# First sweep of a graph kernel: SyncE, not GpSimd, waits for the gathered rows and reports them

## The chip, the cores and the metric

One core of one Trainium2 chip runs the whole program. The metric is the device time of one execution in microseconds (us), median over runs.

## The reference, cut to what matters

A graph of 12,500 nodes (64 features) and 200,000 edges sorted by destination goes through two layers. The first is an attention layer with four heads; the second takes means over neighbours.

```python
h = jnp.maximum(_layernorm(x), 0.0)
# layer 0
x_l, x_r = (h @ W_l + b_l), (h @ W_r + b_r)          # (n, 4 heads, 64)
m = leaky_relu(x_l[src] + x_r[dst] + (ea @ W_e), 0.2)
alpha = einsum('ehf,hf->eh', m, att)                 # a score per edge and head
...                                                  # softmax over the edges of each dst
out = segment_sum(x_l[src] * alpha[..., None], dst).mean(heads) + bias
x = x + relu(batchnorm(out))
# layer 1
h = jnp.maximum(_layernorm(x), 0.0)
x = x + segment_sum(h[src], dst) / deg @ w_l.T + h @ w_r.T + b
```

## The kernel before

The edges are cut into tiles of 128. 200,000 edges make 1563 source tiles (`NT`; 1564 with one of padding, `NG3`). The work goes by 1664 slots (`NS`), one tile each: a tile whose edges end in two blocks of destination nodes stands in two slots, so slots outnumber tiles by about 100. Four slots or four tiles are a quad here: 391 quads of tiles are gathered, 416 quads of slots are worked through, and a slot quad near the end needs tiles gathered some 25 quads earlier in the count.

The program makes three sweeps over the edges with barriers between them. The first makes the scores, the second (after the maxima of the softmax) the sums of the first layer, the third the sums of the second layer. The change is about the first sweep (lines 564 to 709); the other two keep their work.

In the first sweep each engine has its own stream, and semaphores alone tie them:

- GpSimd (`gather_sources`, L586) gathers, a tile at a time, the 128 source rows of `hD` into a ring `HT` of 128 tiles. This stream is written out 1564 times, with no loop. Before each quad it takes one `hf`: six are given at the start, and ScalarE gives one with each slot quad that it begins to copy, so GpSimd is at most six quads ahead by the index. After each eighth gather it waits for the landing of the two quads just issued and adds 1 to `landed` for each (L590).
- SyncE (`load_edges`) loads the edge rows (L574, 16 loads between two table loads), eight slot quads deep in a ring `ZR`; each slot's address comes from a table read from DRAM every 16 slots (L529). Every fourth quad it also loads destination indices for 16 slots, spread over all partitions (L507), after a wait `mf` for VectorE, which must have finished with the half buffer used three quads before (L692).
- ScalarE (`keep_turned`) waits for `landed` to reach the number that a table holds for this slot quad, copies four rows of tiles out of the ring (L634), copies transposed rows for TensorE (L642), and stores each finished quad to `zD` (L657). Every fourth quad it reads 16 offsets from DRAM into registers (L646).
- TensorE (`score_products`) transposes (L603) and multiplies (L616, L617); VectorE (`scores`) weighs and sums (L679, L682) and makes the one-hot matrices (L553).

The loops of SyncE, TensorE, ScalarE and VectorE take 64 slots (16 quads) per turn, 26 turns. The third sweep's gathers (L1535) already work as the first sweep's do after the change: SyncE waits for each quad's semaphore `g1[q]` (L1512) and reports it in `landed3`.

Of the kernel before, what the change touches and what calls it, by code (L numbers as in the profile page):

```python
# [7 lines left out]
NS = 1664  # L8
# [7 lines left out]
NG3 = (NT + 3) // 4 * 4  # L16
# [4 lines left out]
def build(nc, x, src_t, dst_t, dfirst, ea, w_l, b_l, w_r, b_r, w_e, rep, bias, v_l, v_r, cst, trow, out):  # L21
# [4 lines left out]
    ALU, ACT, AX = mybir.AluOpType, mybir.ActivationFunctionType, mybir.AxisListType  # L26
    ds = bass.ds
    V, A, P, Q, S = nc.vector, nc.scalar, nc.tensor, nc.gpsimd, nc.sync
# [92 lines left out]
    class Flow:  # L121
# [12 lines left out]
        def close(self):  # L134
            if self.n:
                self.eng.wait_ge(self.s, self.n).then_inc(self.s, -self.n)
            self.n, self.eng = 0, None

    def take1(eng, sem):
        eng.wait_ge(sem, 1).then_inc(sem, -1)  # L140
# [8 lines left out]
    def dsem():  # L149
        nsem[0] += 1  # L150
        return Tick(f"d{nsem[0]}")
# [335 lines left out]
    def sems(name, n):  # L487
        return [nc.alloc_semaphore(f"{name}{i}") for i in range(n)]

    def flows(name, n):  # L490
        return [Flow(f"{name}{i}") for i in range(n)]

    NQ = G // 4
    hs, landed = sems("hs", 16), nc.alloc_semaphore("landed")
    es, st, mr, mb, mf = flows("es", 8), flows("st", 8), flows("mr", 4), flows("mb", 2), flows("mf", 2)
    gf, t_rdy, zo_rdy, oh_rdy, m_rdy, free1, wt_rdy, fin, hf, hc = flows("p1_", 10)


    S.sem_inc(hf.s, 6)
    for q in st:  # L500
        S.sem_inc(q.s, 16)
    S.sem_inc(mf[1].s, 1)
# [29 lines left out]
    def ahead(eng, ap):  # L532

        eng.lower_ap(ap)
        return ap
# [25 lines left out]
    close(mb[0])  # L561
    def load_edges():

        with S.Fori(0, NS // 64) as i:
            et = Table(S, tabD[1:2, :], i, "e", NT * 128 - 128, 64)
            for j in range(64):
                half = j // 16
                if j % 16 == 8:
                    mf[(half + 1) % 2].take(S)
                    load_rel_turned(ds(i * 4 + half + 1, 1), (half + 1) % 2)  # L570
                if j % 4 == 0:
                    st[(j // 4) % 8].take(S, 16)
                    S.sem_inc(gf.s, 1)
                S.dma_start(zring[:, j % 32, 1, :], ea[ds(et(j), 128), :]).then_inc(es[(j // 4) % 8].s, 16)  # L574
            close(*st, *mf)

    def gather_sources():

        for t in range(NG3):
            q = t // 4  # L580
            if t == 256:
                dAI.wait(Q)
            if t % 4 == 0:
                hf.take(Q)
            at_src = first_src[:, t:t + 1] if t < 256 else more_src[:, t - 256:t - 255]
            Q.indirect_dma_start(HT[:, (t % G) * F:(t % G) * F + F], None, hD, bass.IndirectOffsetOnAxis(at_src, 0)  # L586
                                 ).then_inc(hs[q % 16], 16)
            if t % 8 == 7 or t == NG3 - 1:
                for done in range(q - t % 8 // 4, q + 1):
                    Q.wait_ge(hs[done % 16], 64 * (done // 16 + 1)).then_inc(landed, 1)  # L590
        close(hf)

    def score_products():

# [31 lines left out]

    def keep_turned():

        needs = [A.alloc_register(f"na{q}") for q in range(16)]
        offs = [A.alloc_register(f"ha{j}") for j in range(16)]  # L630

        def source_row(reg, slot):
            at_row = A.snap(reg, min_val=0, max_val=(G - 1) * F)
            return A.copy(zring[:, slot % 32, 0, :], HT[:, ds(at_row, F)])  # L634

        def some(i, last):
            n = 15 if last else 16
            A.load(needs[0:n], needD[0:1, ds(i * 16 + NQ1 + 16, n)])
            for p in range(32):
                q = p // 2  # L640
                t_rdy.take(A)
                A.copy(zo1[:, p % 2, :], PS[:, p % 2, 0:256]).then_inc(zo_rdy.s, 1)  # L642
                if not (last and q == 15):
                    if p % 8 == 0:
                        n = 12 if last and q == 12 else 16
                        A.load(offs[0:n], ringD[0:1, ds(i * 64 + 4 * q + 16, n)])  # L646
                    if p % 2 == 0:
                        gf.take(A)
                        A.wait_ge(landed, A.snap(needs[q], min_val=1, max_val=NG3 // 4))
                    for k in (2 * (p % 2), 2 * (p % 2) + 1):  # L650
                        ins = source_row(offs[4 * (q % 4) + k], 4 * q + 4 + k)
                        if k == 0:
                            ins.then_inc(hf.s, 1)
                        if k == 3:
                            ins.then_inc(hc.s, 1)
                if p % 2 == 1:
                    A.dma_start(zD[ds(i * 16 + q, 1), :, :].rearrange("a p c -> (a p) c"),  # L657
                                zring[:, 4 * (q % 8):4 * (q % 8) + 4, :, :].rearrange("p s t f -> p (s t f)")
                                ).then_inc(st[q % 8].s, 16)
            close(t_rdy, gf)  # L660

        A.load(offs[0:4], ringD[0:1, 12:16])
        gf.take(A)
        A.wait_ge(landed, 1)
        for k in range(4):
            ins = source_row(offs[k], k)
            if k == 0:
                ins.then_inc(hf.s, 1)
        ins.then_inc(hc.s, 1)
        close(gf)  # L670
        with A.Fori(0, NS // 64 - 1) as i:
            some(i, False)
        some(NS // 64 - 1, True)
# [199 lines left out]
    for s in range(12):  # L873
        k = onehot2(s)
# [273 lines left out]
    for b in range(NB + 3):  # L1148
        if b < NB:
            g, u = b // GB, b % GB  # L1150
# [21 lines left out]
            k = b % 2  # L1172
# [11 lines left out]
        if 1 <= b <= NB:  # L1184
            c = b - 1
            g, u = c // GB, c % GB
            k, yg = c % 4, PS[:, 6 + g % 2, 0:GB * F]
# [10 lines left out]
        if b >= 3 and (b - 3) % GB == GB - 1:  # L1198
            g = (b - 3) // GB
            V.wait_ge(sp.s, at["mul", b - 3])  # L1200
            yg, n = PS[:, 6 + g % 2, 0:GB * F].rearrange("p (b f) -> p b f", f=F), GB - (g == NG - 1)
# [9 lines left out]
    sa.wait(V)  # L1211
    W3 = lmS.rearrange("p (w t) f -> p w t f", t=2)
    sg.on(Q.memset(lmS, 0.0))
    g1 = sems("g1", 16)
    assert [q.num for q in g1] == list(range(g1[0].num, g1[0].num + 16))
    for k in (0, 8):
        Q.inc_swdge_sem(g1[k:k + 8], [64] * 8, mode="add")
    gf, o3_rdy, go3, oh_free, seen = flows("p3_", 5)
    i3 = flows("i3_", 4)
    landed3, flushed, placed = (nc.alloc_semaphore(n) for n in ("landed3", "flushed", "placed"))  # L1220
# [209 lines left out]
    RING, ONES, BANKS = 128, 8, 7  # L1430
# [57 lines left out]
    for g in range(13):  # L1488
        p, n = 4 * g, min(4, NB // 2 - 4 * g)
# [51 lines left out]
            some(RING)  # L1541
        some(NG3 % RING)

    gate = [P.alloc_register(f"gt{q}") for q in range(16)]
    SUMP = PS.rearrange("p k c -> p (k c)")

    def sums3():

        with P.Fori(0, NS // 64) as i:
            row = Table(P, rows_of, i, "sl", (RING - 1) * 192, 64)  # L1550
            to = Table(P, sums_at, i, "pb", (BANKS - 1) * 512 + 192, 64)
            P.load(gate[0:8], need_at[0:1, ds(i * 8, 8)])
            P.load(gate[8:16], spill_at[0:1, ds(i * 8, 8)])
            for j in range(64):
                if j % 8 == 0:
                    P.wait_ge(flushed, P.snap(gate[8 + j // 8], min_val=1, max_val=50 - BANKS))
                rows, sums = ahead(P, ring3[:, ds(row(j), 192)]), ahead(P, SUMP[:, ds(to(j), 192)])
                if j % 4 == 0:
                    o3_rdy.take(P)
                if j % 8 == 0:  # L1560
                    P.wait_ge(landed3, P.snap(gate[j // 8], min_val=1, max_val=NG3 // 4))
                ins = P.matmul(sums, oh3[:, (j // 4) % ONES, j % 4, :], rows, start=False, stop=False,  # L1562
                               skip_group_check=True)
                if j % 4 == 0:
                    ins.then_inc(placed, 1)
                if j % 4 == 1:
                    ins.then_inc(gf.s, 1)
                if j % 4 == 3:
                    ins.then_inc(oh_free.s, 1)
            close(o3_rdy)  # L1570
# [8 lines left out]
                                ).then_inc(o3_rdy.s, 1)  # L1579
            close(oh_free)  # L1580

    ends_r = [A.alloc_register(f"en{g}") for g in range(16)]
    dO = dsem()
    outv = out.rearrange("(b p) f -> p b f", p=128)

    def flush3(g):

        if g % 16 == 0:
            A.load(ends_r, ends_i[0:1, g:g + 16])
        A.wait_ge(placed, A.snap(ends_r[g % 16], min_val=1, max_val=NS // 4))  # L1590
        for u in range(2):
            b = 2 * g + u
            ins = A.activation(SUMS[:, b, :, :].rearrange("p t f -> p (t f)"), PS[:, g % BANKS, u * 192:u * 192 + 192],  # L1593
                               ACT.Copy, scale=rc[:, b:b + 1])
        sa.on(ins)
        sa.wait(A)
        A.activation(PS[:, g % BANKS, 0:384], nothing[:, 0:384], ACT.Copy, scale=0.0).then_inc(flushed, 1)
# [73 lines left out]
```

## Time and profile before

| what | value |
|---|---|
| median of 3 runs | 5947.4 us (5946.83 to 5950.52) |
| span of the profiled execution | 5954.0 us |
| TensorE, busy | 3650.6 us (61%) |
| GpSimd, busy | 3619.3 us (61%) |
| VectorE, busy | 3069.5 us (52%) |
| ScalarE, busy | 1484.3 us (25%) |
| first gather of the first sweep | at 82.8 us |
| barrier that ends the first sweep | at 2526.1 us |
| gathers of the third sweep | 3985.6 to 5944.8 us |

The shares are averages over three sweeps with different limits. A sweep has to be read by itself: its gathers and stores stand at known times in the trace, and the gaps between them name what they waited for. The profiled execution took 5954.0 us by its span, 6.6 us over the median of the runs.

### The profile page before, as it was taken

The numbers are of one execution on the slowest core, as the hardware profiler recorded it, in microseconds if no ns is written. First come the engines' busy times: TensorE is split into PE (matmuls) and PEld (weight loads), VectorE is DVE, ScalarE is ACT, GpSimd is POOL, SyncE is SP. The second block draws the span as 40 slices with busy tenths as digits, with TensorE's granted clock in tenths as the row PEclk, the third lists the DMA queues.
The fourth block names the chain that finished last, engine by engine and source line by source line (L and its number), as shares of the span: only waits on it lengthen the run. The fifth ranks groups of instructions, "written<-read, shape, count | busy, mean of one in ns | idle before, by whom it ended". The sixth has DMA issues, their size and how long they took to land. (4 is left out here: it accounts for less than half of the span.)

```text
span 5954.0 us, 73916 instructions
## 1 busy us (share of the span) xinstructions
PE 3650.6 (61%) x15077; PEld 2428.4 (41%) x15078; DVE 3069.5 (52%) x6656; ACT 1484.3 (25%) x6132; POOL 3619.3 (61%) x3589
## 2 busy tenths in 40 slices
PE   5888887777778787749999999832112222221222
PEld 3666666666666666524444445621000000000000
DVE  7655555555555555589999999861111111111112
ACT  2222222222222222256666664520000000000000
POOL 3666666666666666525555554017777777777777
PEclk9998989999999999969999999865555555555555
DMA  7443434333333333323333333141111111111112
GB/s 122 122 118 109 116 110 114 110 113 111 111 113 111 113 112 111 108 89 112 109 111 109 111 110 87 29 69 39 40 40 40 40 40 40 40 40 40 40 40 59
DMA packets 618643, 505.61 MB, mean 85 GB/s; under 512 B 433544, under 2 KB 446882, under 8 KB 618183
## 3 DMA queue, kind: packets, MB, share of 16 engines
q1 hardware_dynamic: 431914, 254.52, 16.0%
q0 software_dynamic: 101184, 130.04, 9.8%
q10 hardware_dynamic: 85341, 118.99, 5.9%
q14 instruction: 157, 1.29, 0.1%
q8 instruction: 47, 0.77, 0.1%
HBM read 374.02 MB, written 128.35 MB: 84 GB/s over the span
## 5 line engine op out<-in xcount | busy, mean ns | idle before, releaser
L1535 POOL DMA_INDIRECT BR<-g2D,mS x1564 | 1479.2, 946 | 703.3 <-issue 694.4
L586 POOL DMA_INDIRECT BR<-hD,AL x1308 | 1245.4, 952 | 767.5 <-issue 328.9
L1562 PE MATMUL PS<-BR,ZR 128*128 x1664 | 389.5, 339 | 1551.4 <-SPq L1512 1515.6
L616 PE MATMUL PS<-Wz,BR 128*128 128x264 f32 x3328 | 1116.2, 419 | 129.4 <-issue 91.5
L679 DVE SCALAR_TENSOR_TENSOR PS<-PS,a 128x528 f32<-128x528 f32 x832 | 596.0, 716 | 1098.3 <-PE PS L617 1084.7
L1577 DVE TENSOR_TENSOR ZR<-PS,ZR 128x512 bf16<-128x512 f32 x416 | 286.9, 691 | 1610.7 <-PE PS L1562 1610.3
L617 PE MATMUL PS<-BR 128*128 x3328 | 1084.7, 410 | 0.0
L940 PE MATMUL PS<-BR,ZR 128*128 128x329 f32 x3328 | 1028.5, 469 | 26.9 <-POOL BR L926 20.9
L1562 PEld LDWEIGHTS PS<-BR,ZR 128*128 128x128 bf16 x1664 | 173.1, 104 | 1767.8 <-SPq L1512 1563.2
L926 POOL TENSOR_TENSOR BR<-ZR,BR 128x768 f32<-128x768 f32 x416 | 615.5, 1480 | 417.7 <-ACT BR L912 415.8
L954 DVE TENSOR_TENSOR BR<-BR,PS 128x329 f32 x1664 | 813.5, 489 | 20.3 <-PE PS L940 13.7
L617 PEld LDWEIGHTS PS<-BR 128*128 128x128 f32 x3328 | 681.6, 205 | 131.9
L940 PEld LDWEIGHTS PS<-BR,ZR 128*128 128x128 f32 x3328 | 502.3, 189 | 552.9 <-DVE ZR L864 520.3
L616 PEld LDWEIGHTS PS<-Wz,BR 128*128 128x128 f32 x3328 | 611.2, 205 | 226.7 <-issue 158.6
L634 ACT COPY ZR<-BR 128x64 f32 x1664 | 324.8, 244 | 1242.3 <-POOLq L590 1084.7
L682 DVE TENSOR_REDUCE alq<-PS 128x8 f32<-128x528 f32 x832 | 578.5, 698 | 0.0
L603 PE MATMUL PS<-C,ZR 128*128 128x128 f32 x1664 | 344.8, 294 | 351.0 <-ACT ZR L634 341.6
L1593 ACT ACTIVATE BR<-PS,rc 128x192 f32<-128x192 f32 x96 | 35.0, 416 | 1899.3 <-PE PS L1562 1726.3
L864 DVE TENSOR_TENSOR ZR<-PS,mR 128x128 f32<-128x128 f32 x1676 | 474.8, 284 | 2.2 <-PEq L162 2.2
L642 ACT COPY BR<-PS 128x256 f32<-128x256 f32 x832 | 306.8, 369 | 588.1 <-PE PS L603 514.7
L603 PEld LDWEIGHTS PS<-C,ZR 128*128 128x128 f32 x1664 | 227.9, 149 | 521.7 <-ACT ZR L634 425.5
L915 ACT ACTIVATE BR<-ZR,BR 128x64 f32<-128x64 f32 x1664 | 440.7, 336 | 0.0
(280 smaller groups left out, 2327.5 us busy)
## 6 DMA issues: line engine op xcount, KB each, us to landing
zD<-ZR ACTq DMA_DIRECT2D x416, 256.0 KB, 2.1
ZR<-zD SPq DMA_DIRECT2D x416, 256.0 KB, 2.6
BR<-relD SPq DMA_DIRECT2D x105, 512.0 KB
ZR<-ea SPq DMA_DIRECT2D x1664, 32.0 KB
BR<-g2D,mS POOLq DMA_INDIRECT x1564, 2.4
BR<-hD,AL POOLq DMA_INDIRECT x1308
AL<-hD SPq DMA_DIRECT2D x28, 224.0 KB, 2.6
BR<-hD,lmS POOLq DMA_INDIRECT x256
```

The lines of the kernel that those rows point to most:

```text
L586: Q.indirect_dma_start(HT[:, (t % G) * F:(t % G) * F + F], None, hD, bass.IndirectOffsetOnAxis(at_src, 0)).then_inc(hs[q % 16], 16)
L603: ins = P.transpose(PS[:, p % 2, (j % 2) * 128:(j % 2) * 128 + 128], zring[:, j % 32, :, :].rearrange("p t f -> p (t f)"), ident)
L616: P.matmul(m, zo1[:, p % 2, (j % 2) * 128:(j % 2) * 128 + 128], Wz, start=True, stop=False)
L617: ins = P.matmul(m, ohT[:, (j // 4) % 2, j % 4, :], xr, start=False, stop=True)
L679: return V.scalar_tensor_tensor(m, m, 0.0, bc(a8.unsqueeze(1), [128, 2, MC]), ALU.max, ALU.mult)
L682: return V.tensor_reduce(alq[:, (p // 8) % 2, 8 * (p % 8):8 * (p % 8) + 8].rearrange("p (s h) -> p s h", h=H), scores_of(p).rearrange("p s ...
L864: return V.tensor_tensor(oh[:, (s // 4) % 4, s % 4, :], iota_ps, bc(mR[:, (s // 16) % 4, s % 16:s % 16 + 1], [128, 128]), ALU.is_equal)
L926: Q.tensor_tensor(r[:, :, 0:192].rearrange("p s (h f) -> p s h f", f=F), bc(hb[:, q % 4, :, 0, :].unsqueeze(2), [128, 4, 3, F]), bc(r[:, : ...
L940: P.matmul(PS[:, j % 7, 0:AC], oh[:, (j // 4) % 4, j % 4, :], rows2(j // 4)[:, j % 4, :], start=True, stop=True).then_inc(ag_rdy.s, 1)
L954: V.tensor_tensor(a, a, PS[:, j % 7, 0:AC], ALU.add).then_inc(c2_acc.s, 1)
L1535: Q.indirect_dma_start(ring3[:, j * 192:j * 192 + 192], None, g2D, bass.IndirectOffsetOnAxis(mS[:, (j // 16) % 4, j % 16:j % 16 + 1], 0)). ...
L1562: ins = P.matmul(sums, oh3[:, (j // 4) % ONES, j % 4, :], rows, start=False, stop=False, skip_group_check=True)
```

## The change

The semaphores `hs` go, and the sixteen `g1` of the third sweep are used in the first one too. A quad's four gathers add 64 to `g1[q % 16]`. Ahead of each group of four quads GpSimd takes the 64 of the earlier round off again (`inc_swdge_sem(..., mode="sub")`), and tells SyncE so (`go`); SyncE tells GpSimd when it has seen a group (`told`, four given at the start). GpSimd waits for no landing. SyncE, behind the four edge loads of slot quad q, waits for the landing of gathered quad q and adds to `landed`. As quad 390 is the last gathered one, SyncE's loop has 24 turns, and the last two are written out, the second of them without waits. Waits on a register's value (one per slot quad on ScalarE in the first sweep, some in the third) get one more register operation in front that holds the value at 1 or more.

```diff
-    hs, landed = sems("hs", 16), nc.alloc_semaphore("landed")
+    g1, landed = sems("g1", 16), nc.alloc_semaphore("landed")
+    for k in (0, 8):
+        Q.inc_swdge_sem(g1[k:k + 8], [64] * 8, mode="add")
...
+    S.sem_inc(told.s, 4)
...
     def load_edges():
-        with S.Fori(0, NS // 64) as i:
+        def some(i, quads):
...
                 S.dma_start(zring[:, j % 32, 1, :], ea[ds(et(j), 128), :]).then_inc(es[(j // 4) % 8].s, 16)
+                if j % 4 == 3 and j // 4 < quads:
+                    q = j // 4
+                    if q % 4 == 0:
+                        take1(S, go.s)
+                    S.wait_ge(g1[q], 64)
+                    S.sem_inc(landed, 1)
+                    if q % 4 == 3:
+                        S.sem_inc(told.s, 1)
             close(*st, *mf)
+        whole_loops = NG3 // 64
+        with S.Fori(0, whole_loops) as i:
+            some(i, 16)
+        for i in range(whole_loops, NS // 64):
+            some(i, max(0, NG3 // 4 - 16 * i))
...
     def gather_sources():
...
+            if t % 16 == 0:
+                told.take(Q)
+                n = min(4, NG3 // 4 - q)
+                Q.inc_swdge_sem(g1[q % 16:q % 16 + n], [64] * n, mode="sub")
+                Q.sem_inc(go.s, 1)
             if t % 4 == 0:
                 hf.take(Q)
...
-                                 ).then_inc(hs[q % 16], 16)
-            if t % 8 == 7 or t == NG3 - 1:
-                for done in range(q - t % 8 // 4, q + 1):
-                    Q.wait_ge(hs[done % 16], 64 * (done // 16 + 1)).then_inc(landed, 1)
+                                 ).then_inc(g1[q % 16], 16)
...
+    def at_least_one(eng, out, value, top):
+        eng.reg_alu(out, value, 1, ALU.max)
+        return eng.snap(out, min_val=1, max_val=top)
...
-                        A.wait_ge(landed, A.snap(needs[q], min_val=1, max_val=NG3 // 4))
+                        A.wait_ge(landed, at_least_one(A, need, needs[q], NG3 // 4))
```

GpSimd's stream before, at the first gathers of the first sweep: `hs0` and so on are the landing semaphores, `p1_8` is `hf`.

```order
L586 DMA BR<-hD,lmS 128x64 [waits d9,sa,d11,p1_8]
L586 DMA BR<-hD,lmS 128x64 x3
L586 DMA BR<-hD,lmS 128x64 [waits p1_8]
L586 DMA BR<-hD,lmS 128x64 x3
L586 DMA BR<-hD,lmS 128x64 [waits hs0,hs1,p1_8]
L586 DMA BR<-hD,lmS 128x64 x3
```

The same place after, where L609 is the subtraction and `p1_11` is `told`:

```order
L609 ISA [waits p1_11]
L614 DMA BR<-hD,lmS 128x64 [waits p1_8]
L614 DMA BR<-hD,lmS 128x64 x3
L614 DMA BR<-hD,lmS 128x64 [waits p1_8]
L614 DMA BR<-hD,lmS 128x64 x3
L614 DMA BR<-hD,lmS 128x64 [waits p1_8]
L614 DMA BR<-hD,lmS 128x64 x3
```

The waits for landings are gone from the stream of gathers, and one instruction per 16 gathers has come.

SyncE's stream before, from the last loads of slot quad 0 on (`st1` is the store that frees the ring, `mf1` the wait for VectorE):

```order
L574 DMA ZR<-ea 128x64
L530 ISA [waits st1]
L574 DMA ZR<-ea 128x64
...
L574 DMA ZR<-ea 128x64
L507 ISA [waits mf1]
L507 DMA BR<-relD 128x2048
L530 ISA [waits st2]
```

And after (`p1_10` is `go`, `g10`, `g11` and `g12` are the landing semaphores `g1[0]`, `g1[1]` and `g1[2]`):

```order
L583 DMA ZR<-ea 128x64
L539 ISA [waits p1_10,g10,st1]
L583 DMA ZR<-ea 128x64
...
L583 DMA ZR<-ea 128x64
L516 ISA [waits g11,mf1]
L516 DMA BR<-relD 128x2048
L539 ISA [waits st2]
...
L583 DMA ZR<-ea 128x64
L539 ISA [waits g12,st3]
```

The landing wait of quad q now stands ahead of all loads of slot quad q+1.

## Rows read from the trace of the kernel before

**Rows 1.** The page: span, busy time of each engine, and its line on L586
```profile
span 5954.0 us, 73916 instructions
...
PE 3650.6 (61%) x15077; PEld 2428.4 (41%) x15078; DVE 3069.5 (52%) x6656; ACT 1484.3 (25%) x6132; POOL 3619.3 (61%) x3589
...
L586 POOL DMA_INDIRECT BR<-hD,AL x1308 | 1245.4, 952 | 767.5 <-issue 328.9 <-ACT ZR L634 302.1 <-DMA BR<-hD,AL 136.6
```

**Rows 2.** Waits, 200 to 2500 us: us in total, times, longest
```profile
ACT ZR L634 <- POOLq L590: 1073.8, 299, 8.1
...
POOL BR L586 <- issue: 376.3, 1180, 1.2
POOL BR L586 <- ACT ZR L634: 338.1, 142, 4.1
```

**Rows 3.** Timeline of GpSimd: start us, us, work [idle before <-releaser]
```profile
1258.51 0.94 POOL L586 DMA_INDIRECT BR<-hD,AL  x1 [2.27 <-ACT ZR L634]
1259.76 0.94 POOL L586 DMA_INDIRECT BR<-hD,AL  x1 [0.30 <-issue]
...
1267.30 0.94 POOL L586 DMA_INDIRECT BR<-hD,AL  x1 [0.30 <-issue]
1270.49 0.94 POOL L586 DMA_INDIRECT BR<-hD,AL  x1 [2.25 <-ACT ZR L634]
```

**Rows 4.** ScalarE's timeline: two quads, then one that reads registers
```profile
153.33 0.33 ACTq L657 DMA_DIRECT2D zD<-ZR  x1
...
157.33 0.34 ACTq L657 DMA_DIRECT2D zD<-ZR  x1
...
163.77 0.39 ACT L634 COPY ZR<-BR 128x64 f32 x2 [4.45 <-SPq L573]
...
164.29 0.34 ACTq L657 DMA_DIRECT2D zD<-ZR  x1
```

**Rows 5.** Line L657, stores of slot quads 0 to 16: count, duration ns, first and last start
```profile
L657 ACTq FUSED_REGOPS  x17: 48/52/57, 144.8 to 219.9; - x17
...
L657 ACTq DMA_DIRECT2D zD<-ZR x17: 333/339/365, 144.9 to 220.0; - x17
...
DMA to landing us min/median/max: 2.1/2.2/2.3
```

**Rows 6.** Busy time by stretch, the second column the length
```profile
144.00:220.00 76.00, 69.11 (x324) 56.06 (x324) 49.41 (x84) 21.64 (x99) 44.32 (x47) 0.97 0.45 128
220.00:311.00 91.00, 72.51 (x322) 57.13 (x321) 49.36 (x84) 21.33 (x97) 58.49 (x62) 0.93 0.41 115
...
3985.00:5945.00 1960.00, 401.98 (x1757) 185.34 (x1756) 332.53 (x475) 58.52 (x144) 1478.47 (x1564) 0.50 0.19 41
```

**Rows 7.** Third sweep, line L1535: duration ns, idle before it, landing
```profile
L1535 POOL DMA_INDIRECT BR<-g2D,mS x1514: 940/944/1155, 4030.3 to 5919.7; - x190
...
  issue: 457.8, 1502
...
DMA to landing us min/median/max: 2.3/2.4/2.6
```

**Rows 8.** GpSimd's timeline at the sweep's start
```profile
82.78 0.94 POOL L586 DMA_INDIRECT BR<-hD,lmS  x1 [39.98 <-ACT BR L462]
...
117.95 0.94 POOL L586 DMA_INDIRECT BR<-hD,lmS  x1 [0.30 <-issue]
137.73 0.94 POOL L586 DMA_INDIRECT BR<-hD,lmS  x1 [18.85 <-ACT ZR L634]
...
144.94 0.94 POOL L586 DMA_INDIRECT BR<-hD,lmS  x1 [2.53 <-ACT ZR L634]
```

**Rows 9.** Timelines at the sweep's end: last gather, copy behind it, last store, barrier
```profile
2505.74 0.94 POOL L586 DMA_INDIRECT BR<-hD,AL  x1 [0.30 <-issue]
...
2509.40 0.39 ACT L634 COPY ZR<-BR 128x64 f32 x2 [6.17 <-POOLq L590]
...
2518.60 0.34 ACTq L657 DMA_DIRECT2D zD<-ZR  x1
2526.11 1.14 ACT L749 COPY BR<-AL 128x512 f32<-128x512 f32 x2 [7.15 <-PEq L162]
```

**Rows 10.** SyncE's queue, timeline: one load of indices, 16 edge loads, a wait
```profile
1246.17 0.35 SPq L507 DMA_DIRECT2D BR<-relD  x1
1246.78 11.67 SPq L574 DMA_DIRECT2D ZR<-ea  x16
1270.33 0.35 SPq L507 DMA_DIRECT2D BR<-relD  x1
```

**Rows 11.** SyncE's two table loads per four quads: duration ns min/median/max
```profile
L529 SPq TENSOR_LOAD <-tabD_ptr x100: 994/1024/1247, 201.6 to 2476.7; - x100
...
L529 SPq TENSOR_LOAD <-tabD x100: 1863/1882/2192, 202.8 to 2478.1; - x100
```

**Rows 12.** Timeline: a gather that began under VectorE's L553
```profile
1212.51 0.47 DVE L553 TENSOR_SCALAR BR<-BR,C 128x512 f32<-128x512 bf16 x1
...
1212.60 1.21 POOL L586 DMA_INDIRECT BR<-hD,AL  x1 [0.30 <-issue]
```

More of the change, by code:

```diff
@@ L493, in build @@
     NQ = G // 4
-    hs, landed = sems("hs", 16), nc.alloc_semaphore("landed")
+    g1, landed = sems("g1", 16), nc.alloc_semaphore("landed")
+    assert [q.num for q in g1] == list(range(g1[0].num, g1[0].num + 16))
+    for k in (0, 8):
+        Q.inc_swdge_sem(g1[k:k + 8], [64] * 8, mode="add")
     es, st, mr, mb, mf = flows("es", 8), flows("st", 8), flows("mr", 4), flows("mb", 2), flows("mf", 2)
-    gf, t_rdy, zo_rdy, oh_rdy, m_rdy, free1, wt_rdy, fin, hf, hc = flows("p1_", 10)
+    gf, t_rdy, zo_rdy, oh_rdy, m_rdy, free1, wt_rdy, fin, hf, hc, go, told = flows("p1_", 12)
     S.sem_inc(hf.s, 6)
+    S.sem_inc(told.s, 4)
     for q in st:
@@ L586, in gather_sources @@
             Q.indirect_dma_start(HT[:, (t % G) * F:(t % G) * F + F], None, hD, bass.IndirectOffsetOnAxis(at_src, 0)
-                                 ).then_inc(hs[q % 16], 16)
-            if t % 8 == 7 or t == NG3 - 1:
-                for done in range(q - t % 8 // 4, q + 1):
-                    Q.wait_ge(hs[done % 16], 64 * (done // 16 + 1)).then_inc(landed, 1)
-        close(hf)
+                                 ).then_inc(g1[q % 16], 16)
+        close(hf, told)
     def score_products():
@@ L627, in keep_turned @@
     def keep_turned():
-        needs = [A.alloc_register(f"na{q}") for q in range(16)]
+        needs, need = [A.alloc_register(f"na{q}") for q in range(16)], A.alloc_register("nd")
         offs = [A.alloc_register(f"ha{j}") for j in range(16)]
@@ L1213, in build @@
     sg.on(Q.memset(lmS, 0.0))
[L1214 to L1217, printed above, removed]
     gf, o3_rdy, go3, oh_free, seen = flows("p3_", 5)
@@ L1542, in gathers3 @@
         some(NG3 % RING)
-    gate = [P.alloc_register(f"gt{q}") for q in range(16)]
+    gate, passed = [P.alloc_register(f"gt{q}") for q in range(16)], P.alloc_register("gp")
     SUMP = PS.rearrange("p k c -> p (k c)")
@@ L1555, in sums3 @@
                 if j % 8 == 0:
-                    P.wait_ge(flushed, P.snap(gate[8 + j // 8], min_val=1, max_val=50 - BANKS))
+                    P.wait_ge(flushed, at_least_one(P, passed, gate[8 + j // 8], 50 - BANKS))
                 rows, sums = ahead(P, ring3[:, ds(row(j), 192)]), ahead(P, SUMP[:, ds(to(j), 192)])
@@ L1560, in sums3 @@
                 if j % 8 == 0:
-                    P.wait_ge(landed3, P.snap(gate[j // 8], min_val=1, max_val=NG3 // 4))
+                    P.wait_ge(landed3, at_least_one(P, passed, gate[j // 8], NG3 // 4))
                 ins = P.matmul(sums, oh3[:, (j // 4) % ONES, j % 4, :], rows, start=False, stop=False,
@@ L1580, in onehots3 @@
             close(oh_free)
-    ends_r = [A.alloc_register(f"en{g}") for g in range(16)]
+    ends_r, ended = [A.alloc_register(f"en{g}") for g in range(16)], A.alloc_register("ed")
     dO = dsem()
@@ L1589, in flush3 @@
             A.load(ends_r, ends_i[0:1, g:g + 16])
-        A.wait_ge(placed, A.snap(ends_r[g % 16], min_val=1, max_val=NS // 4))
+        A.wait_ge(placed, at_least_one(A, ended, ends_r[g % 16], NS // 4))
         for u in range(2):
```

## The prediction

> **What bounds the kernel now.** I read the page first, but no engine is above 61% [rows 1], and the shares mix three sweeps, so I went on by sweep. In the waits of the first sweep the largest is ScalarE waiting for GpSimd's report of landed gathers, 1073.8 us [rows 2]. GpSimd is then the next engine to ask about, and its timeline shows a fixed pattern: eight gathers start 1.25 us apart (0.94 of work and 0.30 of gap), then comes a gap of 2.25 to 2.27, which is the wait for the last two quads to land [rows 3]. The profile files this gap under ScalarE's copy, because the next gather also has a wait for `hf` and that semaphore moved last; the copy itself had only been let go by the same landing. From 1258.51 to 1270.49 is 11.98 us for eight gathers, so 1.50 each; with the longer gaps that also occur, the sweep's 1564 gathers from 82.78 to 2505.74 take 1.55 each [rows 8, 9]. GpSimd's own work is no more than that of the 1.25. The landing wait is therefore what sets the sweep, and one in eight gathers pays for it.
>
> How fast could the slots go if gathers were no limit? At the start six quads lie ready, and slot quads 0 to 16 are stored from 144.9 to 220.0 [rows 5]: 75.1 us for 16, 4.69 each. Within it, quads go at 4.0 us, TensorE's own pace (it is busy 69.11 of 76.00 us), and each fourth takes about 7 because ScalarE reads its offsets from DRAM in between [rows 4, 6]. The next 16 quads take 91 us [rows 6], as GpSimd has become the limit: 4 gathers of 1.55 are 6.2 per tile quad, and 391 tile quads serve 416 slot quads, so 5.8 per slot quad.
>
> **The landing waits go from GpSimd.** What is left per gather is the work, 952 ns in the mean [rows 1], and the gap. The gaps named "issue" are 376.3 us over 1180, 0.319 each [rows 2]; the 0.30 seen everywhere and a few longer ones. Period 1.271 us. The lowest it can be is 1.25, the pattern of rows 3; the third sweep, where GpSimd already waits for no landing, holds 1.25 through the sweep: 1564 gathers in 1960 us [rows 6, 7]. I take 1.271, as it is of this sweep, with VectorE and SyncE at work beside it.
>
> **What is added to GpSimd** is one subtraction of semaphores per 16 gathers and a wait for `told`. The third sweep has the same two at the same place and its period stays 1.25 [rows 7], so they lie beside the gathers' own work: nothing. `told` runs four groups (16 quads) back, which landed long ago. `hf` lets GpSimd be six quads ahead: 6 x 5.08 = 30 us, while a slot quad starts 6 to 14 us behind the landing of its index (below). It holds only at the start.
>
> One row speaks against 1.271. The gather at 1212.60 began just after VectorE's L553 and took 1.21 instead of 0.94, 0.27 more [rows 12]. There is one L553 per slot quad. If each hit a gather, the period would be 1.25 + 0.27/4 = 1.32 us, or +75 us over 1535 gathers. The mean of 952 against the usual 944 ns says that few hit; GpSimd will be busy 75% of the time instead of 61%, so a few more will. I leave 1.271 and keep 1.32 for the range. The Trainium skill ("SBUF — State Buffer", section "SBUF: two separate sides") says that VectorE in a 2-port mode locks GpSimd out for the whole instruction, so that it cannot write its descriptors. Rival 5 is the case in which every hit costs all of L553.
>
> **The gathers' end.** Gather 28 starts at 144.94, when ScalarE has begun slot quad 1 [rows 8]; nothing changes before that but the landing waits in the first 24, whose last starts at 117.95 [rows 8] and would start at 111.5 (23 periods of 1.25): either way GpSimd then waits for the first slot at 137.73. 1535 more periods: 144.9 + 1535 x 1.271 = 2095.9. From the last gather's start to ScalarE's copy behind its landing it is now 3.66 us [rows 9]; I take 3.6, so quad 390 is reported at 2099.5.
>
> **What SyncE's new waits move.** Behind each wait stand the `st` wait, the table loads and the four edge loads of the next slot quad, and TensorE's transposes wait for those. So slot quad q+1 cannot start until gathered quad q has landed, whatever `needs` says. Before, slots ran ahead of the gathers' index by what the duplicated tiles allow, 25 quads at the end, and the last store came 12.9 us after the last gather began [rows 9]. Now 25 slot quads (391 to 415) are still to be done when the last gather has landed. This is the cost of the change. The first of them takes about 8 us: four loads at 0.52 (11.67 us for 16, less 2.9 for the table loads between them [rows 10, 11]), 2.1 to land (stores and gathers take 2.1 to 2.6 [rows 5, 7]), 3.5 for transposes, copy, products up to its store. 24 more go at the free pace: 24 x 4.69 = 112.6. From the last store to the barrier 7.5 [rows 9]. Sum: 2099.5 + 8 + 112.6 + 7.5 = 2227.6, against 2526.1 now: 298.5 us less. Bounds of the tail: 4.0 per quad (TensorE alone) gives 17 less, 5.7 (91/16) gives 24 more.
>
> **Does SyncE keep up?** Four slot quads take it 0.6 for the indices and 11.7 for the edges and tables, 12.3 us, and it stands idle for 12 more [rows 10]. The new waits are about 12 small instructions, under 1 us. It has 20.3 us (16 x 1.271). With no lead, a quad with table loads starts late: landing, 2.9 tables, 2.1 loads, 2.1 landing, 7.1 us to the transposes, then 4.45 of ScalarE's register reads [rows 4]. This lag heals before the next four, as the free pace for four is 18.8 against 20.3. The `mf` wait, three quads back, is 15.2 us of gathers back, and by the same sum VectorE finishes the first half of a quad some 8 to 14 after the landing before it (an estimate: 4.2 or 7.1 of loads and landing, 4.45 of register reads where they fall, 3.5 of products): close, but not on the path, since GpSimd has its 30 us.
>
> **The rest.** The register operations on ScalarE (one per slot quad) are paid in its gaps, and in the tail 25 x 0.05 (such an operation takes 52 ns [rows 5]). In the third sweep TensorE and ScalarE are busy 402 and 59 of 1960 us and wait for gathers [rows 6]; their clamps cost nothing. If they were all exposed, 0.05 x 416 x 2 is 40 us, which needs TensorE to be the limit there, and it isn't by a factor of four. Second sweep: untouched.
>
> **Sum** against the profiled execution: 5954.0 - 298.5 = 5655.5. It lay 6.6 above the median of the runs, so the forecast is 5649 us.
>
> **The rivals.**
> (1) *The edge loads become the limit.* SyncE has no lead any more, so its table loads come in full on top of the free pace: 18.8 + 2.9 = 21.7 us for four quads, over the 20.3 of the gathers. Then `hf` holds GpSimd, and the sweep takes 144.9 + 104 x 21.7 + 7.5 = 2409, 117 less than now: about 5830. For it: 12.3 us of serial work, 2.1 of landing and the `mf` wait are in one chain now. Against it: loads of the next quad overlap the products of this one, and only the part that outlasts them counts.
> (2) *Slower: the gathers hold each other up.* Now at most eight are in flight; without the wait the queue might fill, and each would have to wait for an earlier one's transfer. It decides at a period of (2526.1 - 144.9 - 131.7)/1535 = 1.465 us, since the tail of 25 slot quads is lost in any case. At 1.50 it is 53 us slower: 6000. Against it: the third sweep's rows are larger and ran at 1.25 with 2.4 us to land [rows 7]. For it: this sweep's DMA share is 0.41 to 0.45 against 0.19 there [rows 6].
> (3) *The tail costs nothing*, because slots keep their lead over the gathers: 25 x 4.69 less, 5532. The order of SyncE's stream speaks against it.
> (4) *The wait only moves*: `go`, `told` or `hf` hold GpSimd about as long as landings did, and the time stays within 0.2%. It needs a slot pace of 5.7 again.
> (5) *VectorE shuts GpSimd out*: each L553 takes its whole 0.48 us [rows 12] from the gathers, period 1.25 + 0.48/4 = 1.37, 152 us over the main case, 5801. Against it: the hit in rows 12 cost 0.27, and the mean over all gathers is 952 ns, 8 over the usual 944 [rows 1, 7], where this would make it 1.06. This is the port rule of the Trainium skill named above, taken at its full length.
>
> **How the numbers follow.** Main case 78%: with period 1.25 and tail pace 4.0 it is 5649 - 32 - 17 = 5600, with 1.32 and 5.7 it is 5649 + 75 + 24 = 5748; its own range is 5600 to 5750. Rival 1 has 11%, rival 2 3%, rival 3 3%, rival 4 3%, rival 5 2%. A range of 5600 to 5800 takes in nearly all of the main case and the near side of rival 1, and leaves out less than 2 in 10. Faster by over 0.2% (12 us, about what a measurement of this kernel can tell): 0.94. Within: 0.03. Slower: 0.03.
>
> **What would show it.** In the profile after: gathers of the first sweep 1.25 to 1.28 apart with no 2.25 gaps, the last at about 2096; the last store of slots about 120 us after it instead of 13, and in that time stores 4.7 us apart in the mean; the barrier near 2228; the third sweep's 1960 us unchanged. ScalarE's waits should turn from GpSimd to SyncE or TensorE's transposes, and SyncE's wait for VectorE (12 us per four quads) should be nearly gone. I am wrong if gathers show gaps that end with `hf` (rival 1), if a gather grows well beyond 0.95 us (rival 2, or L553 hitting more often), or if the tail is not there.

## The result, and the profile after

The changed kernel takes 5633.1 us (median of 4 runs, 5629.8 to 5635.4), the kernel before 5947.1 in the same session: ratio 0.9471, 95% interval 0.9457 to 0.9484. The forecast was 5649, and 314 us came off where 298 were forecast. The profiled execution has a span of 5634.1 us against 5954.0.

The page after: the third line shows the first sweep's gathers, mean 957 ns, and the idle time ahead of them, 398.8 us for 1308 gathers where it was 767.5 [rows 1].

```profile
span 5634.1 us, 74164 instructions
...
PE 3557.3 (63%) x15077; PEld 2373.5 (42%) x15078; DVE 3078.2 (55%) x6656; ACT 1483.2 (26%) x6132; POOL 3629.8 (64%) x3589
...
L614 POOL DMA_INDIRECT BR<-hD,AL x1308 | 1251.9, 957 | 398.8 <-issue 390.5 <-ACT ZR L659 7.9 <-POOLq L136 0.3
```

The waits between 200 and 2080 us (who, for whom: us, times, longest), to set beside [rows 2]:

```profile
ACT BR L667 <- PE PS L628: 1030.8, 638, 5.5
...
POOL BR L614 <- issue: 444.8, 1459, 0.3
...
ACT ZR L659 <- SPq L582: 180.6, 65, 3.3
...
POOL BR L614 <- ACT ZR L659: 8.8, 29, 0.3
```

ScalarE's 1073.8 us of waiting for GpSimd's reports are gone. Its largest wait is now for TensorE's transposes. GpSimd's longest gap in this window is 0.3 us. SyncE's own queue shows where the landing waits went, and that its waits for VectorE have nearly vanished (they were 12 us per four quads [rows 10], now 33.3 us in all):

```profile
SPq L589 <- DMA BR<-hD,AL: 575.5, 246, 3.8
SPq L589 <- DMA BR<-hD,lmS: 43.8, 21, 3.5
SPq L516 <- DVEq L717: 33.3, 8, 8.9
```

GpSimd's timeline after (start, us, work, idle before). There is no landing gap as in [rows 3]; in the whole sweep no gap behind gather 28 is over 0.35 us. One gather took 1.20 us, right behind VectorE's one-hots:

```profile
1267.38 0.94 POOL L614 DMA_INDIRECT BR<-hD,AL  x1 [0.30 <-issue]
1268.53 0.48 DVE L562 TENSOR_SCALAR BR<-BR,C 128x512 f32<-128x512 bf16 x1
1268.62 1.20 POOL L614 DMA_INDIRECT BR<-hD,AL  x1 [0.30 <-issue]
1270.12 0.94 POOL L614 DMA_INDIRECT BR<-hD,AL  x1 [0.30 <-issue]
```

The sweep's end after, from three timelines. The last gather starts at 2082.43, the last store of a slot quad at 2200.48, the barrier is at 2208. In [rows 9] the store came 12.9 us after the last gather, and now it comes 118.0 us after:

```profile
144.21 0.94 POOL L614 DMA_INDIRECT BR<-hD,lmS  x1 [2.49 <-ACT ZR L659]
...
2082.43 0.94 POOL L614 DMA_INDIRECT BR<-hD,AL  x1 [0.30 <-issue]
...
2200.48 0.34 ACTq L682 DMA_DIRECT2D zD<-ZR  x1
2207.99 1.14 ACT L774 COPY BR<-AL 128x512 f32<-128x512 f32 x2 [7.14 <-PEq L167]
```

Busy time by stretch (the columns after the length are TensorE, its weight loads, VectorE, ScalarE, GpSimd, granted clock, DMA share, GB/s). In the tail GpSimd does nothing and TensorE is busy 103.81 of 111 us. The third sweep's stretch is as in [rows 6]:

```profile
2089.00:2200.00 111.00, 103.81 (x497) 84.99 (x496) 76.12 (x131) 32.54 (x148) 0.00 (x0) 0.98 0.37 117
...
3664.00:5624.00 1960.00, 403.77 (x1757) 186.46 (x1755) 332.65 (x475) 58.58 (x144) 1477.70 (x1563) 0.50 0.19 41
```

### The profile page after: what moved, and what is told of

It reads as the page before. It is cut to its first block and busy times, and to the rows that moved or that the text cites. A ratio compares the mean times of both kernels' runs of the same rounds, so it can differ in the third digit from the quotient of the medians.

```text
span 5634.1 us, 74164 instructions
## 1 busy us (share of the span) xinstructions
PE 3557.3 (63%) x15077; PEld 2373.5 (42%) x15078; DVE 3078.2 (55%) x6656; ACT 1483.2 (26%) x6132; POOL 3629.8 (64%) x3589
## 5 line engine op out<-in xcount | busy, mean ns | idle before, releaser
L614 POOL DMA_INDIRECT BR<-hD,AL x1308 | 1251.9, 957 | 398.8 <-issue 390.5
L641 PE MATMUL PS<-Wz,BR 128*128 128x264 f32 x3328 | 1078.1, 407 | 60.0 <-issue 35.5
L642 PE MATMUL PS<-BR 128*128 x3328 | 1047.6, 397 | 0.0
L642 PEld LDWEIGHTS PS<-BR 128*128 128x128 f32 x3328 | 656.0, 197 | 119.6
L641 PEld LDWEIGHTS PS<-Wz,BR 128*128 128x128 f32 x3328 | 588.0, 197 | 153.3 <-issue 81.3
L628 PE MATMUL PS<-C,ZR 128*128 128x128 f32 x1664 | 328.1, 282 | 195.8 <-DMA ZR<-ea 156.8
```

Source lines behind the costliest of these rows:

```text
L628: ins = P.transpose(PS[:, p % 2, (j % 2) * 128:(j % 2) * 128 + 128], zring[:, j % 32, :, :].rearrange("p t f -> p (t f)"), ident)
L641: P.matmul(m, zo1[:, p % 2, (j % 2) * 128:(j % 2) * 128 + 128], Wz, start=True, stop=False)
L642: ins = P.matmul(m, ohT[:, (j // 4) % 2, j % 4, :], xr, start=False, stop=True)
```

## The experiments

Times are medians; the ratio is to the kernel before, measured in the same session, where it took 5949 to 5960 us.

**The clamps alone.** The register operations, nothing else:

```diff
-                        A.wait_ge(landed, A.snap(needs[q], min_val=1, max_val=NG3 // 4))
+                        A.wait_ge(landed, at_least_one(A, need, needs[q], NG3 // 4))
```

> The kernel before, with the register operation ahead of each wait on a register's value and nothing else of the change. My theory (the gain is the landing wait that left GpSimd): ratio to before 1.000, within 0.2%, since ScalarE has 25% and in the third sweep 3% to do. Rival (part of the 314 us comes from the waits' new form, or it costs in the third sweep): 0.995 or less, or 1.003 or more.

5950.95 us, ratio 1.0001 (0.9992 to 1.0010). The clamps cost and gain nothing that can be measured. All of the 314 us belongs to the rest of the change. The following kernels based on the kernel before have the clamps too.

**The landing wait doubled.**

```diff
-            if t % 8 == 7 or t == NG3 - 1:
-                for done in range(q - t % 8 // 4, q + 1):
-                    Q.wait_ge(hs[done % 16], 64 * (done // 16 + 1)).then_inc(landed, 1)
+            if t % 4 == 3:
+                Q.wait_ge(hs[q % 16], 64 * (q // 16 + 1)).then_inc(landed, 1)
```

> The kernel before with the clamps, and GpSimd waits for the landing after each four gathers instead of after each eight: the suspected cost is doubled. A landing gap is 2.47 us in the mean in the trace of before, 2.16 more than the usual 0.305, and there are 196 more of them. My theory: 5947 + 423 = 6370 us. Rival (the slots set the pace and GpSimd only follows): clearly less than 6250 us, as a part of the new gaps would lie in slack.

6304.5 us, ratio 1.0599 (1.0583 to 1.0615). GpSimd's timeline has the gap every four gathers:

```profile
1264.06 0.94 POOL L591 DMA_INDIRECT BR<-hD,AL  x1 [0.30 <-issue]
1267.25 0.94 POOL L591 DMA_INDIRECT BR<-hD,AL  x1 [2.25 <-ACT ZR L638]
...
1271.00 0.96 POOL L591 DMA_INDIRECT BR<-hD,AL  x1 [0.30 <-issue]
1274.14 0.94 POOL L591 DMA_INDIRECT BR<-hD,AL  x1 [2.19 <-ACT ZR L638]
```

GpSimd stops for a landing ahead of 195 more gathers (the expectation counted 196), and that costs 355 us, 1.8 us each, close to the gap of 2.19 to 2.25 less the usual 0.30. The forecast of 423 had taken the mean gap of the kernel before, 2.47, in which longer ones count that do not come more often when the waits do: behind gather 28, gaps over 2.6 us are 47 of 192 landing gaps before and 43 of 383 here. The wait is paid nearly one for one: the slots offer next to no slack to hide it.

**GpSimd keeps the wait, but for older gathers.** Behind eight gathers it waits for the two quads of the eight before; in the second kernel, behind each quad for the quad before:

```diff
+            seen_now = ()
+            if t % 8 == 7 and t > 8:
+                seen_now = range(q - 3, q - 1)
+            if t == NG3 - 1:
+                seen_now = range(q - 2, q + 1)
+            for done in seen_now:
+                Q.wait_ge(hs[done % 16], 64 * (done // 16 + 1)).then_inc(landed, 1)
```

> The kernel before with the clamps; GpSimd still does all the waiting and reporting, but behind gathers 8i to 8i+7 it waits for the two quads of the eight before, which are 10 us old. SyncE is as before, with no landing wait. My theory (the landing gap is the whole gain, and the tail of 25 slot quads in the changed kernel comes from SyncE's order): gathers 1.263 apart, the last at about 2083 us, the last store 13 to 20 us behind it instead of 118, barrier near 2105, time about 5530 us, 100 less than the changed kernel. Rival A (the tail has another cause, the slots cannot go faster than in the changed kernel): 5620 to 5640 us. Rival B (it matters that another engine waits): 5900 us or more.

5537.9 us, ratio 0.9309 (0.9295 to 0.9324). No gap, the last gather at 2085.46, the last store 11.7 us behind it:

```profile
2085.46 0.94 POOL L591 DMA_INDIRECT BR<-hD,AL  x1 [0.30 <-issue]
...
2097.20 0.34 ACTq L666 DMA_DIRECT2D zD<-ZR  x1
2104.71 1.14 ACT L758 COPY BR<-AL 128x512 f32<-128x512 f32 x2 [7.15 <-PEq L167]
```

```diff
+            if t % 4 == 3 and q:
+                Q.wait_ge(hs[(q - 1) % 16], 64 * ((q - 1) // 16 + 1)).then_inc(landed, 1)
+            if t == NG3 - 1:
+                Q.wait_ge(hs[q % 16], 64 * (q // 16 + 1)).then_inc(landed, 1)
```

> As e3_wait_late, but GpSimd waits behind each quad for the quad before, 5 us old instead of 10. A landing takes about 2.4 us from its gather's start plus 0.94, so it is over by then. My theory: as e3_wait_late, 5538 us within 0.2%, no landing gap. Rival (a landing sometimes takes over 5 us, or twice as many waits cost in themselves): 5560 us or more.

5538.6 us, ratio 0.9310 (0.9295 to 0.9326), the same, with the last gather at 2085.65 and the last store at 2097.31. The gathers' gain needs no other engine: what cost was waiting for a transfer just issued. These two beat both kernels, by 6.9% and by 1.7%. They also settle a name in the profile. The gaps of [rows 3] stood as waits for ScalarE's L634, yet `hf` is unchanged here and the gap is gone, so it was the landing.

**SyncE's waits spread.** The changed kernel, with the wait for gathered quad q behind the loads of slot quad q + 24q/391, and in a second kernel q + 12q/391 (SyncE's stream is written out for both; where the waits stand fits this graph's table of needs):

```diff
-                if j % 4 == 3 and j // 4 < quads:
-                    q = j // 4
+                q = gathered_at.get(16 * i + j // 4)
+                if j % 4 == 3 and q is not None:
...
+        gathered_at = {q + 24 * q // 391: q for q in range(NG3 // 4)}
```

> The changed kernel; SyncE's wait for gathered quad k stands behind the loads of slot quad k + 24k/391 instead of k, so 24 surplus slot quads are spread over the sweep, and SyncE's stream is written out. My theory (the tail is the order of SyncE's stream): last store 13 to 25 us behind the last gather, about 5530 us, as e3_wait_late. Rival A (another cause for the tail): 5620 to 5640. Rival B (without a lead of its own SyncE becomes the limit as soon as slots must go at 4.75 us instead of 5.05): 5560 to 5620 us.

> As e4_syncE_spread, but the wait for gathered quad k stands behind the loads of slot quad k + 12k/391: half of the surplus is spread, 13 slot quads are left when the last gather lands instead of 25 (the changed kernel) or 1 (e4). My theory (each slot quad left costs its free pace, 4.46 to 4.7 us): 13 x 4.6 = 60 us less tail than 25 x 4.6, so about 5633 - 12 x 4.5 = 5579 to 5585 us, midway. Rival (the tail is one fixed cost that goes or stays): near 5633 or near 5541.

5541.2 us, ratio 0.9313 (0.9299 to 0.9327), and 5588.2, ratio 0.9392 (0.9376 to 0.9408). Last gather and last store of the first, then of the second:

```profile
2089.87 0.94 POOL L612 DMA_INDIRECT BR<-hD,AL  x1 [0.30 <-issue]
...
2104.76 0.34 ACTq L680 DMA_DIRECT2D zD<-ZR  x1
```

```profile
2085.65 0.95 POOL L612 DMA_INDIRECT BR<-hD,AL  x1 [0.30 <-issue]
...
2150.91 0.34 ACTq L680 DMA_DIRECT2D zD<-ZR  x1
```

The last wait, for gathered quad 390, stands behind the loads of slot quad 390 in the changed kernel, 413 in the first of these two and 401 in the second, so 25, 2 and 14 slot quads are left (the expectation counted 1 and 13). The tail is 118.0, 14.9 and 65.3 us long, which is 4.5 us for each quad from 25 to 2. So the tail comes from the order of SyncE's stream, and SyncE has time enough for a slot pace of 4.75 us: that is the mean in the first of the two between the stores of slot quads 60 and 400.

**Half the lead.**

```diff
-    S.sem_inc(hf.s, 6)
+    S.sem_inc(hf.s, 3)
```

> The changed kernel with 3 instead of 6 given at the start, so GpSimd may be 3 quads ahead of the slots. It has gathered 12 tiles instead of 24 when the slots start, which costs 3 x 5.05 = 15 us for certain. My theory (a slot quad begins 6 to 14 us behind the landing of its index): with 3 quads the slack is 13 to 15 us less the lag, so gathers wait for hf only where a loop turns or registers are read: 5633 + 15 + 5 to 40, so 5653 to 5690 us. Rival (the slots are close behind the gathers, no lead needed): 5648. Rival (SyncE's chain of waits is near the limit and needs the whole lead): 5750 us or more.

5649.0 us, ratio 0.9495 (0.9480 to 0.9511): 16 us over the changed kernel. The three quads that are not ready at the start account for it: gather 28 starts at 159.29 instead of 144.21. In its waits from 200 to 2080 us no gap of GpSimd is over 0.3 us:

```profile
POOL BR L614 <- issue: 442.3, 1451, 0.3
...
POOL BR L614 <- ACT ZR L659: 12.5, 41, 0.3
```

So slots follow the gathers closer than I had worked out, and once the slots run three quads of lead do as well as six.

**More of VectorE's one-hots.** One more such instruction per slot quad, with 256 instead of 512 columns, whose output nobody reads:

```diff
                 if p % 2 == 1:
                     onehots_turned(p // 2 + 2).then_inc(oh_rdy.s, 1)
+                    k = (p // 2 + 2) % 4
+                    V.tensor_scalar(unused, rB[:, ((p // 2 + 2) // 4) % 2, 4 * k:4 * k + 2, :],
+                                    pidx, None, ALU.is_equal)
```

> The changed kernel with one more VectorE instruction per slot quad, of the same kind as the one-hot line and half as long, whose output nobody reads. In the changed kernel the one-hots lengthen 110 gathers, by 22 us in all from gather 28 on. My theory (a gather that begins under such an instruction takes about 0.26 us more, nothing else): 30 to 45 us in all, the last gather 10 to 22 us later, time 5643 to 5658 us. Rival (GpSimd is shut out for all of VectorE's instruction each time): 416 x 0.25 = 104 us more, about 5735. Rival (it is not VectorE that lengthens them): 5633.

5635.9 us, ratio 0.9473 (0.9458 to 0.9489), against 5633.1: no difference. The extra instruction is there and takes 332 ns at least and 349 in the median:

```profile
L719 DVE TENSOR_SCALAR BR<-BR,C x376: 332/349/577, 200.7 to 2076.6; 128x256 f32<-128x256 bf16 x188
```

By the durations of all gathers from the 28th on, what lies over 0.944 us sums to 21.4 us here and 22.4 in the changed kernel (13.8 in the kernel before), although 157 gathers instead of 107 are over 1.0 us. So my rule of 0.26 us for each gather that begins under a one-hot instruction is not right, and the rival in which VectorE shuts GpSimd out for its whole instruction (104 us) is far off. In the changed kernel the mean gather that starts 0.1 to 0.2 us behind such an instruction's start takes 1.15, one during which the instruction starts in the first 0.3 us takes 0.944. So it matters when the two meet.

The new instruction is not free to the gathers, though. 63 of the 157 overlap it and no one-hot of the kernel's own, 5.1 us over 0.944 in all; one that overlaps neither is never over 1.0. The first row below is the new instruction, the second such a gather:

```profile
240.78 0.35 DVE L719 TENSOR_SCALAR BR<-BR,C 128x256 f32<-128x256 bf16 x1
240.88 1.06 POOL L614 DMA_INDIRECT BR<-hD,lmS  x1 [0.30 <-issue]
```

The gathers that overlap one of the kernel's own lost about as much less, 15.8 us instead of 21.8, as the two met at other moments. That the sum stayed is thus a balance in this run. It does not show that the number of instructions is without effect.

**ScalarE's offsets from SBUF**, once in the changed kernel and once in the kernel that waits for the quad before:

```diff
+    ring_at = sm.rearrange("p k b -> p (k b)")[1:2, 0:NS - 4].bitcast(i32)
+    dma(S, ring_at, ringD[0:1, 16:NS + 12], dB)
...
-                        A.load(offs[0:n], ringD[0:1, ds(i * 64 + 4 * q + 16, n)])
+                        A.load(offs[0:n], ring_at[:, ds(i * 64 + 4 * q, n)])
```

> The changed kernel; the ring offsets that ScalarE reads into registers every fourth quad come from a copy in SBUF instead of from DRAM. The prediction put the 7 us of each fourth quad down to these reads. My theory: the read shrinks from 1.1 + 2.0 us to about the 1.1 us that TensorE's table read from SBUF takes; in the tail of 25 slot quads six such quads get 1.5 to 2.5 us faster, 9 to 15 us in all: 5618 to 5624. Nothing is gained ahead of the tail, as GpSimd sets that stretch (last gather at 2082 us still). Rival (another cause for the slow fourth quad): 5633.

> e8_late_one_quad (GpSimd waits for the quad before) with the ring offsets in SBUF. My theory (with the tail gone the gathers alone set the sweep): the last gather stays at 2085 us, the last store comes 8 to 12 us behind it, time 5533 to 5538 us, within 0.2% of e8's 5538.6. Rival (slots at 4.7 us a quad are as much the limit as the gathers, and faster slots shorten the sweep): 5525 us or less.

5633.4 us, ratio 0.9454 (0.9437 to 0.9471), and 5540.6, ratio 0.9300 (0.9284 to 0.9317). The read did shrink, and the slow fourth quad with it. The lines of the read in the changed kernel and in the new one, then stores in the changed kernel (gaps 4.0, 6.6, 3.4, 4.1) and in the new one (4.1, 4.8, 4.0, 4.0):

```profile
L671 ACTq TENSOR_LOAD <-ringD_ptr x94: 1018/1047/1944, 215.2 to 2076.5; - x94
...
L671 ACTq TENSOR_LOAD <-ringD x94: 1907/1972/2967, 216.5 to 2077.7; - x94
```

```profile
L673 ACTq TENSOR_LOAD <-sm x104: 783/1029/1211, 141.4 to 2182.0; - x104
```

```profile
302.62 0.34 ACTq L682 DMA_DIRECT2D zD<-ZR  x1
306.63 0.34 ACTq L682 DMA_DIRECT2D zD<-ZR  x1
313.20 0.34 ACTq L682 DMA_DIRECT2D zD<-ZR  x1
316.58 0.34 ACTq L682 DMA_DIRECT2D zD<-ZR  x1
320.64 0.34 ACTq L682 DMA_DIRECT2D zD<-ZR  x1
```

```profile
301.50 0.34 ACTq L684 DMA_DIRECT2D zD<-ZR  x1
305.56 0.34 ACTq L684 DMA_DIRECT2D zD<-ZR  x1
310.33 0.34 ACTq L684 DMA_DIRECT2D zD<-ZR  x1
314.33 0.34 ACTq L684 DMA_DIRECT2D zD<-ZR  x1
318.33 0.36 ACTq L684 DMA_DIRECT2D zD<-ZR  x1
```

But 9 to 15 us were expected in the tail, and the time did not move. I had compared only the slow quad (6.6 to 4.8) and left out that the quad behind it had been making up 0.6: the four gaps above sum to 18.0 and 16.8 us, and in the tail the four from slot quad 392 on to 18.1 and 16.8, so a read is worth 1.3 us there. And of the reads in the tail only two, with slot quads 392 and 396, still fetch a pointer first. ScalarE's last turn is written out, its reads need none, and there four quads that hold only such a read take 16.8 us in both kernels. So 2 to 3 us were to be had. In the trace the tail is 115.9 us instead of 118.0 and the barrier comes 3.7 us earlier, within the noise of the runs. In the second kernel the time did not fall either, so with the tail gone the gathers alone set the sweep.

## Why the prediction was right, and where it was off

- *The landing wait sets the sweep*: shown. Stopping twice as often costs 355 us, making it old removes it, and the clamps have no part.
- *Period 1.271 us*: measured 1.263 (2082.43 less 144.21 over 1535), 13 us too long in the sum. The term that was mis-sized is the 0.319 us of gap, which measured 0.305: 21 us less in the sum, while the gathers' own work, 0.958 us in the mean instead of 0.952, was 9 us more. The gap's excess over 0.305 came from 26 gaps of about 0.94, one each 56 gathers, always the gap one gather behind a landing wait, as here in the kernel before:

```profile
1221.08 0.94 POOL L586 DMA_INDIRECT BR<-hD,AL  x1 [2.25 <-ACT ZR L634]
1222.96 0.94 POOL L586 DMA_INDIRECT BR<-hD,AL  x1 [0.94 <-issue]
```

I carried them over as if the sweep had them by nature. The two kernels of the first experiments, whose landing waits hold, have 26 such gaps each, at the same gathers; of the others only the last shows any over 0.35 us, two. So they belonged to the cost of the waits. What comes each 56 gathers, and why it does not show without waits for transfers just issued, stays open.
- *The one-hots' hit*: the mean went from 952 to 957 ns, 8 us in all, inside the bound. It follows at least the timing: when the two instructions meet. The Trainium skill ("SBUF — State Buffer", section "SBUF: two separate sides") has the loser of the shared ports blocked for the winner's whole instruction. The measurement differs. Here no gather lost more than 0.27 us, and the one at 1268.62 above lost 0.26 when 0.39 us of the one-hot instruction at 1268.53 were still to come. In which mode VectorE ran that instruction no row shows.
- *The tail*: from the last gather's start to the barrier 125.6 us, forecast 131.7. Its cause, SyncE waiting for gathered quad q ahead of the loads of slot quad q+1, is shown by the two spread kernels. The free pace was 4.46 us in it instead of 4.69 (last stores 2089.03 to 2200.48 for 25), as four-quad steps in ScalarE's written-out turn are shorter, 16.8 us instead of 18.1. This is the other small term: 6 us, of which the first of the 25 gave 0.8. One input was a little off without weight: the 11.67 us less 2.9 over 16 loads are 0.55 each, not 0.52.
- *SyncE keeps up; `hf` and `told` hold nobody*: right, with more room than I gave it. The step that was wrong is the lag of 6 to 14 us behind the landing. From slot quad 60 on ScalarE begins to copy slot quad q in the median 0.3 us behind the start of gathered quad q's last gather, and 5.7 at most, so mostly before that quad has landed. SyncE's stream lets slot quad q go with the landing of gathered quad q-1, one earlier than this part of the prediction had it, and most slots need no later one. That three quads of lead suffice fits this.
- *The fourth quad's 7 us is ScalarE's register read*: right in kind, but only 1.3 us net per read go with the DRAM read and its pointer.
- *Second and third sweep unchanged*: 3426 us from barrier to end against 3428 before.

The two terms (13 and 6 us) are the 19 by which the sweep's gain of 318 was over the forecast of 298.5. They had the same sign; that the result lies 16 us from the forecast is no product of errors that cancel, except in the period, where 21 and 9 stood against each other. By the medians 314 us came off and by the profiled executions 320, as the one of before lay 6.6 us over its median and the one of after 1.

## What to carry to other kernels

In a stream that sets the pace, a wait for the transfer just issued costs nearly its whole latency: here 1.8 us for each group of gathers on GpSimd. Before moving the wait to another engine, try to wait for the transfer before: it gave the same gathers here and, with nothing queued behind the wait, saved 95 us more. Where a wait does move to another engine's stream, count what stands behind it there, and if the two streams run at different counts (391 against 416), the difference comes due at the end.

## What the runs showed of the hardware

- A gather by GpSimd of 128 rows takes 1.25 us from start to start, 0.94 and a gap of 0.30, for rows of 256 bytes and of 384 alike, and behind a wait for its landing the gap to the next is mostly 2.2 us instead of 0.30.
- In the three kernels whose GpSimd waits for transfers just issued, one gap in 56 is about 0.94 us instead of 0.30, 26 in the sweep, and all 26 are gone in the kernels without such waits. What makes them no run shows.
- A gather that starts 0.1 to 0.2 us behind a 128x512 one-hot instruction of VectorE takes 1.15 us instead of 0.944; one that starts up to 0.3 us ahead of it loses nothing.
- 16 registers read from DRAM on ScalarE take 1.05 us for the pointer and 1.97 for the values; from SBUF, 1.03 in all.
